# Turning the last layer's identity part by DMA transposes in place of TensorE transposes

## The edit

y32 is split on VectorE into two f16 halves, y16. For each stage the sync engine's queue issues 16 DMAs with `transpose=True` (2 halves x 4 node blocks x 2 feature blocks, 128x128 f16 each) from SBUF to SBUF, and VectorE adds the two turned halves into yI. The TensorE transposes and ScalarE's copies are gone. VectorE's loop over the stages is now unrolled. y16 lies in z_lo and yT16 in ring.

```diff
+        y16 = flat(z_lo, 1, F16).rearrange("p (s c f) -> p s c f", s=2, c=CG)
+        yT16 = ring[:, 0, 0:CG * D].bitcast(F16).rearrange("p (s h n) -> p s h n", s=2, h=2)
...
-            for c, d in zip(stores, stores[1:]):
+
+            def turn(it):
+
+                sp.wait_ge(yI_split, it + 1)
+                if it > 0:
+                    sp.wait_ge(yI_ready, it)
+                for s in range(2):
+                    for c in range(CG):
+                        for h in range(2):
+                            sp.dma_start(yT16[:, s, h, c * P:(c + 1) * P], y16[:, s, c, h * P:(h + 1) * P],
+                                         transpose=True).then_inc(yT_in, 16)
+
+            turn(0)
+            turn(1)
+            for k, (c, d) in enumerate(zip(stores, stores[1:])):
                 sp.wait_ge(o_done, d)
                 sp.dma_start(out_v[:, c:d, :], xs[:, c:d, :]).then_inc(stored, 16)
+                if k + 2 < G:
+                    turn(k + 2)
...
             def identity(it):
 
                 if it > 0:
-                    act.wait_ge(yt_mm, it)
+                    act.wait_ge(yI_split, it)
...
-            def identity_copy(it):
-
-                act.wait_ge(yt_mm, it + 1)
-                for h in range(2):
-                    last = nc.scalar.activation(yI[:, h, :], work[:, h, :], ACT.Copy)
-                last.then_inc(yI_copied, 1)
...
             def a_plus_i(it, h, parts=1):
 
                 dve.wait_ge(acc_done, it * 2 + (4 * 6 + h + 1))
-                dve.wait_ge(yI_copied, it + 1)
...
+            def split_yI(it):
+
+                dve.wait_ge(yI_done, it + 1)
+                if it > 0:
+                    dve.wait_ge(yT_in, 16 * 4 * CG * it)
+                yh, yl = y16[:, 0], y16[:, 1]
+                step(nc.vector.tensor_copy(yh, y32))
+                nc.vector.tensor_tensor(yl, y32, yh, ALU.subtract).then_inc(yI_split, 1)
+
+            def joined_yI(it):
+
+                dve.wait_ge(yT_in, 16 * 4 * CG * it + 16 * 4 * CG)
+                nc.vector.tensor_tensor(yI, yT16[:, 0], yT16[:, 1], ALU.add).then_inc(yI_ready, 1)
+                dve.wait_ge(yI_ready, it + 1)
...
-            with dve.Fori(0, G - 1) as it:
+            split_yI(0)
+            joined_yI(0)
+            for it in range(G - 1):
                 for h in range(2):
                     a_plus_i(it, h)
                     dve.wait_ge(g_hi, it * 2 + (4 + h + 1))
                     g_low(h)
+                split_yI(it + 1)
                 result(it)
+                joined_yI(it + 1)
...
-            def y_transposed(it):
-
-                pe.wait_ge(yI_done, it + 1)
-                if it > 0:
-                    pe.wait_ge(yI_copied, it)
-                for h in range(2):
-                    for c in range(CG):
-                        last = nc.tensor.transpose(work[:, h, c * P:(c + 1) * P], y32[:, c, h * P:(h + 1) * P],
-                                                   eye[:, :])
-                last.then_inc(yt_mm, 1)
```

More of the change, by code:

```diff
@@ L213, in adjacency_net @@
         yI_done = sem("yI_done")
-        yt_mm = sem("yt_mm")
-        yI_copied = sem("yI_copied")
+        yI_split = sem("yI_split")
+        yT_in = sem("yT_in")
+        yI_ready = sem("yI_ready")
         gw_mm = sem("gw_mm")
@@ L450, in _ @@
             identity(0)
-            identity_copy(0)
             act.wait_ge(z_split, 4 * 6)
@@ L457, in _ @@
                 result_relu(it - 1)
-                identity_copy(it)
                 g_high(it, 0)
@@ L1139, in _ @@
             pe.wait_ge(x_relu, G)
-            y_transposed(0)
             pe.wait_ge(z_split, 4 * 6)
@@ L1146, in _ @@
                 if it == 1:
-                    unit(7, bank(0), IT, {2: lambda: last_product(0, 0), 5: lambda: last_product(0, 1),
-                                          10: lambda: y_transposed(1)})
+                    unit(7, bank(0), IT, {2: lambda: last_product(0, 0), 5: lambda: last_product(0, 1)})
                 else:
-                    unit(7, bank(0), it * IT, {6: lambda: last_product(it - 1, 1), 10: lambda: y_transposed(it)})
+                    unit(7, bank(0), it * IT, {6: lambda: last_product(it - 1, 1)})
                 unit(8, bank(1), it * IT, {7: lambda: next_first_product(it)})
```

## The program it belongs to

```python
h = jnp.maximum(_layernorm(x, axis=-1), 0.0)
x = x + _L0_gnn_ref(h, adj, W1, W2, W3, W4, W5, W6)    # six times z = relu(adj @ (z @ W))
h = jnp.maximum(_layernorm(x, axis=-1), 0.0)
adj_hat = adj + jnp.eye(n)
d_inv_sqrt = adj_hat.sum(axis=1) ** (-0.5)
adj_norm = d_inv_sqrt[:, None] * adj_hat * d_inv_sqrt[None, :]
return x + jax.nn.relu(adj_norm @ h @ W)
```

## The kernel as it stood

| | |
|---|---|
| median of 3 runs | 382.31 us (382.3 to 382.84) |
| the profiled execution | 384.3 us, span 382.5 us |
| TensorE matmuls (PE) | 370.5 us busy, 97% |
| VectorE (DVE) | 158.2 us, 41% |
| ScalarE (ACT) | 152.1 us, 40% |
| granted TensorE clock, mean | 0.996 |
| chain of waits, share of TensorE | 89% |

### Profiler output for the unedited kernel

The page is one execution under the profiler, slowest core; times in us unless marked ns, Lnnn a source line. Parts: engine busy times, 40 slices in busy tenths (PEclk is TensorE's granted clock), DMA queues, the critical chain, the costliest instruction groups (busy, mean ns, idle before and its releaser), DMA issues.

```text
span 382.5 us, 4959 instructions
## 1 busy us (share of the span) xinstructions
PE 370.5 (97%) x1848; PEld 187.4 (49%) x1850; DVE 158.2 (41%) x383; ACT 152.1 (40%) x187; POOL 17.7 (5%) x29
## 2 busy tenths in 40 slices
PE   6989999899999999999999999999999999999995
PEld 5544545355455454544454444445554555555552
DVE  3579998788310041241232532036644311310212
ACT  3599899962322453343330000031334420410401
POOL 2101010000000000000003001011001000000000
PEclk9899999999999999999999999999999999999999
DMA  7957675602355546423200000000000010010101
GB/s 256 381 187 272 234 259 222 219 27 68 154 219 219 219 141 215 195 110 118 103 0 2 0 0 1 2 0 0 2 0 0 3 55 2 0 55 2 55 2 55
DMA packets 10178, 38.76 MB, mean 101 GB/s; under 512 B 944, under 2 KB 6064, under 8 KB 6064
## 3 DMA queue, kind: packets, MB, share of 16 engines
q1 hardware_dynamic: 10160, 38.51, 28.0%
HBM read 36.41 MB, written 2.10 MB: 101 GB/s over the span
## 4 chain that ended last, share of the span: by engine, by line
PE 89%; DVE 4%; DMA 3%; ACT 2%; issue 1%; SPq 0%; DVEq 0%; POOL 0%; ACTq 0%
PE acc L937 18%; PE acc L938 18%; PE acc L939 18%; PE acc L890 11%; PE acc L963 6%; PE acc L966 3%; PE acc L977 3%; DMA ring<-in_adj_t 3%; PE work L884 2%; DVE at_lo L541 1%; PE acc L1014 1%; PE work L997 1%; ACT at_hi L323 1%; PE work L1108 1%; PE work L986 1%
## 5 line engine op out<-in xcount | busy, mean ns | idle before, releaser
L937 PE MATMUL acc<-at_lo,z_hi 128*128 128x512 f16 (+1 forms) x256 | 97.0, 379 | 0.0
L938 PE MATMUL acc<-at_hi,z_lo 128*128 128x512 f16 (+1 forms) x256 | 97.0, 379 | 0.0
L939 PE MATMUL acc<-at_hi,z_hi 128*128 128x512 f16 (+1 forms) x256 | 97.0, 379 | 0.0
L939 PEld LDWEIGHTS acc<-at_hi,z_hi 128*128 128x128 f16 x256 | 25.1, 98 | 30.2
L541 DVE SCALAR_TENSOR_TENSOR at_lo<-ring,ascale,at_hi 128x2048 f16<-128x2048 f32 x16 | 37.6, 2348 | 3.7 <-ACT at_hi L323 3.7
L937 PEld LDWEIGHTS acc<-at_lo,z_hi 128*128 128x128 f16 x256 | 25.2, 99 | 28.1 <-issue 0.7
L938 PEld LDWEIGHTS acc<-at_hi,z_lo 128*128 128x128 f16 x256 | 25.1, 98 | 27.9 <-issue 0.3
L890 PE MATMUL acc<-ring,z_hi 128*128 128x512 f32 x64 | 30.7, 627 | 1.3 <-DMA ring<-in_adj_t 1.1
L323 ACT ACTIVATE at_hi<-ring,ascale 128x2048 f16<-128x2048 f32 x16 | 31.8, 1990 | 0.1
L890 PE MATMUL acc<-ring,z_lo 128*128 128x512 f32 x64 | 29.4, 597 | 1.7 <-DMA ring<-in_adj_t 1.6
L963 PE MATMUL acc<-at_hi,z_hi 128*128 128x512 f16 x128 | 30.8, 380 | 0.0
(11 more groups left out here) (188 smaller groups left out, 382.3 us busy)
## 6 DMA issues: line engine op xcount, KB each, us to landing
ring<-in_adj_t SPq DMA_DIRECT2D x16, 1024.0 KB, 4.9
ring<-in_adj SPq DMA_DIRECT2D x16, 1024.0 KB, 4.8
xs<-in_x SPq DMA_DIRECT2D x3, 512.0 KB, 10.6
out<-xs SPq DMA_DIRECT2D x3, 512.0 KB, 2.9
xs<-in_x SPq DMA_DIRECT2D x2, 256.0 KB, 4.7
w7s<-in_L_gnn_W SPq DMA_DIRECT2D x1, 256.0 KB, 2.9
out<-xs SPq DMA_DIRECT2D x1, 256.0 KB, 2.2
out<-xs SPq DMA_DIRECT2D x2, 128.0 KB, 2.0
```

Source lines behind the costliest of these rows:

```text
L937: nc.tensor.matmul(out_, zh, b, start=first, stop=False)
L938: nc.tensor.matmul(out_, zl, a, start=False, stop=False)
L939: return nc.tensor.matmul(out_, zh, a, start=False, stop=last)
```

## Forecast, written ahead of the run

The prediction took TensorE as the bound in the last layer: waits for the transposing DMAs of 10.5 + 4.7 + 6.0 + 6.0 = 27 us, less 3.5 us of removed transposes, 23.7 us more, gave 406 us, range 389 to 438 us.

## Timing with the edit

Change in run time: +17.1%.

| | before | after |
|---|---|---|
| median | 382.57 us (4 runs, the three above and one more) | 448.82 us (4 runs, 446.8 to 450.34) |
| ratio, 95% interval | | 1.1707 [1.1663, 1.175] |
| profiled execution, span | 384.3 us, 382.5 us | 448.98 us, 446.9 us |
| TensorE matmuls busy | 370.5 us | 376.4 us |
| mean granted TensorE clock | 0.996 | 0.924 |

The kernel became 17% slower, about 66 us. Three lines of the page after: TensorE's busy share and its clock in 40 slices of 11.2 us, and the chain that ended last, by engine.

A forecast was written before the change was run, and what follows sets the result against it.

The forecast's parts named there:

- TensorE is the bound, and 3.5 us of its transposes leave the path: Last layer: TensorE runs product after product; four sets of eight transposes, 0.87 us each, leave the path that sets the end.
- VectorE's split of y at most 2.7 us, its join of the turned halves 1.4 us: Between identity and a_plus_i: four 128x512 passes at 0.68 us, at most 2.7 us, and a join of 1.4 us.
- A set of sixteen transposing DMAs at 12.7 us: Between split and join, on one queue: each issue costs 1.6 times the plain 0.40 us, 12.7 us a set, taken as likeliest.
- the sum: TensorE's waits over four stages, 10.5 + 4.7 + 6.0 + 6.0 = 27 us, less 3.5 us: 23.7 us more, 406 us.
- the lower bound: Sixteen DMAs at the plain price: 6.4 us to issue, 2.5 us to land, about 9 us a set; kernel about 391 us.
- The likeliest case: A set of sixteen transposing DMAs between split and join takes 12.7 us, and the kernel 406 us.
- The room for a set before TensorE waits: Last layer, time free for a set: 2.2 us in the first stage, about 8 in the second, 6.7 in third and fourth.
- The way to the other side: Sixteen transposes issued and landed in 4 us, only the first stage waiting 1.8 us: 380.6 us; chance of faster 0.05.

## Looking back

### Why the prediction was wrong

The main cause of the measured 66 us: each transposing DMA keeps the sync queue about 1.27 us from issue to next issue, with half of its source partitions just as long. Sixteen in a row and the landing of the last put 21.5 us between the split and the join, and the stages have only 3 to 10 us of room for it before TensorE has to wait. TensorE stood still 18.4 us in the first stage and 39.9 us in the three others, 58.3 us. With the transposes alone left out the kernel took 380.5 us, 1.1% less than before; with half of them 404.7 us; with each next set begun a stage earlier 412.4 us.

- **TensorE is the bound, and 3.5 us of its transposes leave the path: right.** With the DMAs left out, three stages became 2.6 us shorter together, three times the 0.87 us of a set.
- **VectorE's split of y at most 2.7 us, its join of the turned halves 1.4 us: near enough.** They took 1.9 and 1.2 us.
- **A set of sixteen transposing DMAs at 12.7 us, from an issue 1.6 times a store's 0.40 us: this step failed.** No row priced a transposing DMA, and the guess of 0.64 us stands against 1.27 us from issue to issue; from the first issue to the last are 15 x 1.27 us, and with 2.4 us for the last one to land that is the measured 21.5 us. So TensorE waited 58.3 us where the sum had 27 us. Even the same blocks copied plainly took 0.60 us for each issue, so the lower bound, 9 us for a set at the stores' price, was low as well: plain copies took 11.5 us. The likeliest case was put near the lower bound, and the range ended at 438 us, though nothing in the profile bounded the price from above; it should have been wider there.
- **The room for a set before TensorE waits, 2.2, 8, 6.7 and 6.7 us in the four stages: right, a little small.** With these and a set of 21.5 us the waits are 19.3 + 13.5 + 14.8 + 14.8 = 62.4 us; 18.4 + 11.5 + 14.2 + 14.2 = 58.3 us were measured, which leaves 3 to 10 us of room. The predicted sum with the measured set is 382.3 + 62.4 - 3.5 = 441.2 us.
- **Not in the sum: the clock.** The sum held every matmul at full speed. From 296 to 330 us, around TensorE's first wait, the mean granted clock was 0.70, and the matmuls behind the wait start 0.43 us apart instead of 0.215. In all the matmuls became 9.6 us longer. Some 3 us of that ran ahead of the next wait for the DMAs and only shortened it; 6.4 us reached the end: with the waits filled with matmuls, which kept the clock at 1.00, VectorE waited that much less for the products. The 441.2 us of the point above and these 6.4 us make 447.6 us, against 448.8 us measured. (The kernel with the filled waits took 444.9 us, 4 us less and not 6.4, as its four sets together took 2.3 us longer.)
- **The way to the other side, a set issued and landed within 4 us,** was refuted by the same DMAs: a single transpose lands 2.4 us after its issue begins, and the sixteenth begins 19 us after the first.

That the waits follow from a set's time less its room, and not from transposes disturbing other work, is shown by the run with each next set begun one stage earlier: with the same 64 DMAs, at 20.8 to 21.1 us for the issues of a set, the last two waits were gone. The Trainium skill, DMA: Bandwidth & Descriptors, "Rules for kernel authors", advises to issue a DMA early and wait for it late; this run agrees, with 412.4 against 448.8 us, though it stays 7% (28 us) above the kernel before, which took 384.7 us when measured next to it.

What makes the price of an issue was not opened further: with 64 source partitions instead of 128 it was 1.228 us instead of 1.232 us, and other sizes and a second queue were not tried.

### What to carry to other kernels

Cost a batch of small DMAs as the number of instructions times the time from issue to issue of that very kind on the queue, plus one landing, and compare it with the room between producer and consumer; where no row has the kind, time one before relying on it. Moving work off the bound engine pays only what it took there, here 0.87 us per stage, and a chain of 25 us (split, set, join) in its place must fit beside a 24 us stage to cost nothing. If it must be used, start it as early as its input allows, and count a lower clock of TensorE behind each new wait.

### What the runs showed of the hardware

- An SBUF-to-SBUF transposing DMA of 128x128 f16 kept the sync queue 1.23 us, with 64x128 elements 1.23 us too; the plain copy of the same block 0.60 us; a store to HBM of 128 to 512 KB 0.40 us. The landing was 2.4, 1.9 and 2.0 to 2.9 us.
- The transposes moved little for their time: the rates in 40 slices from 290 us on in the changed kernel (with the stores among them)

```profile
DMA  0011111000111113000011111300001111140004
GB/s 0 2 30 26 25 25 25 4 2 9 27 25 26 30 51 102 0 4 0 8 25 25 25 25 25 134 0 0 4 0 25 25 25 25 25 142 0 0 0 134
```

Where the transposes run the rate is 25 GB/s, with the DMA engines busy a tenth of the time and the queue issuing without a pause. The Trainium skill, DMA: Bandwidth & Descriptors, "Latency and other measured facts", has 261 GB/s as the effective rate of a DMA transpose, measured on one kernel with a non-contiguous middle dimension; this case, with 32 KB for each, has a tenth of that, and the queue and not the engines set the pace. The same page, "Issuing engines are not separate DMA queues", quotes that the time to initiate a DMA "is usually small relative to the DMA itself"; here it is not small: each took 1.23 us to initiate, half of the 2.4 us from its issue to its landing, and sixteen took 20.2 us to initiate.
